# Turning the sixteen layer-0 row sums of a two-layer graph kernel by VectorE square transposes and GpSimd copies instead of TensorE transposes

## The edit

All sixteen layer-0 rows take the way that rows 10 to 14 took: VectorE transposes the 32 x 32 squares of the sums (step 2), GpSimd makes sixteen copies of 32 x 128 into `partial_in`, and the ScalarE copy and the TensorE transposes of layer 0 are gone. The steps of these rows run from 2 to 15 instead of 2 to 12 (rows 0 to 9 and 15) or 3 to 17 (rows 10 to 14). On GpSimd the copies of a row now stand ahead of the store of its partial sums. Two pairs of steps that wait on one another share an index now: VectorE's "stats b" and ScalarE's "std" (11), and VectorE's "norm b" and ScalarE's "x1 hi" (14).

```diff
--- before.py
+++ after.py
@@ -88,36 +88,19 @@
 
 
 ACT_STEPS = {
-    0: {2: "sums", 3: "partial", 4: "scale", 9: "std", 12: "x1 hi"},
+    0: {3: "partial", 8: "scale", 11: "std", 14: "x1 hi"},
     1: {5: "relu a", 6: "relu b", 10: "std", 11: "norm a", 12: "norm b"},
 }
 DVE_STEPS = {
-    0: {3: "inverse", 5: "y", 6: "stats a", 7: "stats b", 9: "rstd", 10: "norm a", 11: "norm b", 12: "x1 lo"},
+    0: {2: "squares", 7: "inverse", 9: "y", 10: "stats a", 11: "stats b", 12: "rstd", 13: "norm a", 14: "norm b",
+        15: "x1 lo"},
     1: {2: "add", 3: "x1", 6: "y", 7: "stats a", 8: "stats b", 9: "vare", 10: "rstd"},
 }
-PE_STEPS = {0: {1: "turn"}, 1: {2: "turn"}, "moved": {}}
-
-MOVED_ROWS = range(10, BLOCKS - 1)
+PE_STEPS = {0: {}, 1: {2: "turn"}}
+TAIL = 13
+
 SQUARE = 32
 SQUARES = P // SQUARE
-ACT_STEPS["moved"] = {3: "partial", 10: "scale", 14: "std", 17: "x1 hi"}
-DVE_STEPS["moved"] = {5: "squares", 9: "inverse", 11: "y", 12: "stats a", 13: "stats b", 14: "rstd", 15: "norm a",
-                      16: "norm b", 17: "x1 lo"}
-
-
-def kind(r):
-    return "moved" if r in MOVED_ROWS else ROWS[r][0]
-
-
-def turned_before(r):
-
-    return sum(1 for q in range(r) if q not in MOVED_ROWS)
-
-
-def moved_before(r):
-    return sum(1 for q in range(r) if q in MOVED_ROWS)
-
-TAIL = 13
 
 
 LAST_ROW = len(ROWS) - 1
@@ -129,7 +112,8 @@
 
 def steps_due(steps, p):
 
-    return [(r, steps[kind(r)][p + 1 - ROW_END[r]]) for r in range(LAST_ROW) if p + 1 - ROW_END[r] in steps[kind(r)]]
+    return [(r, steps[ROWS[r][0]][p + 1 - ROW_END[r]]) for r in range(LAST_ROW)
+            if p + 1 - ROW_END[r] in steps[ROWS[r][0]]]
 
 
 def graph_two_layers(nc, adj_tiles, xT, neigh_W, lin_WT, w_nodes, W_agg, partials, out):
@@ -202,7 +186,8 @@
         h_ps = ctx.enter_context(nc.psum_tensor("h_ps", [P, 2, TILE_CHUNKS, 2, FEAT], F32))
         acc_partial = [h_ps[:, 1, 2 * n:2 * n + 2, :, :].rearrange("p c w f -> p (c w f)") for n in range(2)]
 
-        moved_v = partial_in[:, :].rearrange("p (s f) -> p s f", s=SUBS)
+        moved = partial_in[:, :].rearrange("p (s f) -> p s f", s=SUBS)
+        squares = sumT[:, :].rearrange("p (s n) -> p s n", s=SUBS)
         stage_flat = stage[:, :, :].rearrange("p s f -> p (s f)")
         part_flat = part[:, :, :].rearrange("p s f -> p (s f)")
         y_flat = [b[:, :, :].rearrange("p s f -> p (s f)") for b in y]
@@ -256,12 +241,11 @@
         lo_made = sem("lo_made")
         hi_used = sem("hi_used")
         tile_used = sem("tile_used")
-        sum_copied = sem("sum_copied")
+        squares_made = sem("squares_made")
+        squares_moved = sem("squares_moved")
         sum_added = sem("sum_added")
         partial_copied = sem("partial_copied")
         turned_made = sem("turned_made")
-        squares_made = sem("squares_made")
-        squares_moved = sem("squares_moved")
         part_made = sem("part_made")
         deg_made = sem("deg_made")
         inv_made = sem("inv_made")
@@ -325,28 +309,27 @@
             pool.wait_ge(ident_zero, 1)
             nc.gpsimd.affine_select(out=ident[:, :], in_=ident[:, :], compare_op=ALU.not_equal, fill=1.0, base=0,
                                     pattern=[[-1, FEAT]], channel_multiplier=1).then_inc(ident_made, 1)
-            for n in range(BLOCKS - FIRST_SHARING):
-                pool.wait_ge(partial_copied, n + 1)
-                pool.dma_start(partials[n, :, :], stage_flat).then_inc(partial_stored, 16)
-                r = n + FIRST_SHARING
-                if r in MOVED_ROWS:
-
-                    pool.wait_ge(squares_made, moved_before(r + 1))
-                    pool.wait_ge(part_made, r)
-                    squares = sumT[:, :].rearrange("p (s n) -> p s n", s=SUBS)
-                    for feats in range(SQUARES):
-                        fr = slice(feats * SQUARE, (feats + 1) * SQUARE)
-                        for some in range(SQUARES):
-                            nr = slice(some * SQUARE, (some + 1) * SQUARE)
-                            done = nc.gpsimd.tensor_copy(moved_v[nr, :, fr], squares[fr, :, nr])
-                    done.then_inc(squares_moved, 1)
+            for b in range(BLOCKS):
+
+                if b:
+                    pool.wait_ge(part_made, b)
+                pool.wait_ge(squares_made, b + 1)
+                for feats in range(SQUARES):
+                    fr = slice(feats * SQUARE, (feats + 1) * SQUARE)
+                    for some in range(SQUARES):
+                        nr = slice(some * SQUARE, (some + 1) * SQUARE)
+                        done = nc.gpsimd.tensor_copy(moved[nr, :, fr], squares[fr, :, nr])
+                done.then_inc(squares_moved, 1)
+                if b >= FIRST_SHARING:
+                    n = b - FIRST_SHARING
+                    pool.wait_ge(partial_copied, n + 1)
+                    pool.dma_start(partials[n, :, :], stage_flat).then_inc(partial_stored, 16)
             pool.wait_ge(partial_stored, 16 * (BLOCKS - FIRST_SHARING))
             for i, b in enumerate(LAYER1_ROWS):
                 if shared(b):
 
                     pool.wait_ge(sum_added, i)
-                    if i == 1:
-                        pool.wait_ge(part_made, BLOCKS - 1)
+                    pool.wait_ge(part_made, BLOCKS)
                     pool.dma_start(partial_in[:, :], partials[b - FIRST_SHARING, :, :]).then_inc(partial_loaded, 16)
                 if i:
                     before = LAYER1_ROWS[i - 1]
@@ -385,14 +368,7 @@
             def finish(r, step):
                 layer, b, _ = ROWS[r]
                 i = r - BLOCKS
-                if step == "sums":
-                    act.wait_ge(tile_used, ROW_END[r])
-                    if r:
-                        act.wait_ge(turned_made, turned_before(r))
-                    if r - 1 in MOVED_ROWS:
-                        act.wait_ge(squares_moved, moved_before(r))
-                    nc.scalar.copy(sumT[:, :], acc[r % 2][:, :]).then_inc(sum_copied, 1)
-                elif step == "partial" and shared(b):
+                if step == "partial" and shared(b):
                     act.wait_ge(tile_used, ROW_END[r])
                     if b > FIRST_SHARING:
                         act.wait_ge(partial_stored, 16 * (b - FIRST_SHARING))
@@ -402,12 +378,11 @@
                     if r:
                         act.wait_ge(y_made, r)
                     for s in range(SUBS):
-                        sums = moved_v if r in MOVED_ROWS else turned_v
-                        done = nc.scalar.activation(part[:, s, 0:LAST], sums[:, s, 0:LAST], ACT.Copy,
+                        done = nc.scalar.activation(part[:, s, 0:LAST], moved[:, s, 0:LAST], ACT.Copy,
                                                     scale=inv_deg[:, s:s + 1])
                     done.then_inc(part_made, 1)
                 elif step in ("relu a", "relu b"):
-                    act.wait_ge(turned_made, turned_before(r + 1))
+                    act.wait_ge(turned_made, i + 1)
                     act.wait_ge(y_made, r)
                     for s in (0, 1) if step == "relu a" else (2, 3):
                         done = nc.scalar.activation(part[:, s, :], turned_v[:, s, :], ACT.Relu,
@@ -528,22 +503,22 @@
                 if step == "squares":
                     dve.wait_ge(tile_used, ROW_END[r])
 
-                    dve.wait_ge(turned_made, turned_before(r))
-                    dve.wait_ge(squares_moved, moved_before(r))
+                    if r:
+                        dve.wait_ge(squares_moved, r)
                     nc.vector.transpose(sumT[:, :], acc[r % 2][:, :]).then_inc(squares_made, 1)
                 elif step == "inverse":
-                    if r in MOVED_ROWS:
-                        dve.wait_ge(squares_moved, moved_before(r + 1))
-                    else:
-                        dve.wait_ge(turned_made, turned_before(r + 1))
+                    dve.wait_ge(squares_moved, r + 1)
                     if r:
                         dve.wait_ge(part_made, r)
-                    nc.vector.tensor_scalar(deg1[:, :], (moved_v if r in MOVED_ROWS else turned_v)[:, :, LAST], 1.0, None, ALU.add).then_inc(deg_made, 1)
+                    nc.vector.tensor_scalar(deg1[:, :], moved[:, :, LAST], 1.0, None, ALU.add).then_inc(deg_made, 1)
                     dve.wait_ge(deg_made, b + 1)
                     nc.vector.reciprocal(inv_deg[:, :], deg1[:, :]).then_inc(inv_made, 1)
                 elif step == "add":
                     dve.wait_ge(tile_used, ROW_END[r])
-                    dve.wait_ge(turned_made, turned_before(r))
+                    if i:
+                        dve.wait_ge(turned_made, i)
+                    else:
+                        dve.wait_ge(squares_moved, BLOCKS)
                     if shared(b):
                         dve.wait_ge(partial_loaded, 16 * sum(1 for c in LAYER1_ROWS[:i + 1] if shared(c)))
```

(27 more changed lines are left out.)

## The program it belongs to

```python
def _L0_gnn_ref(features, adj, neigh_W, lin_W):
    h = features @ neigh_W.T
    deg = adj.sum(axis=1, keepdims=True) + 1.0
    h = adj @ h / deg
    return jnp.concatenate([features, h], axis=-1) @ lin_W.T

def _L1_gnn_ref(X, A_hat, w, W_agg):
    agg = jax.nn.relu(jnp.matmul(jnp.matmul(A_hat, X), W_agg))
    s = jax.nn.sigmoid(w)[:, None]
    return s * agg + (1.0 - s) * X

x = _layernorm(x + _L0_gnn_ref(x, adj, L0_gnn_neigh_W, L0_gnn_lin_W))
x = _layernorm(x + _L1_gnn_ref(x, adj, L1_gnn_w, L1_gnn_W_agg))
```

## Baseline

| | before |
|---|---|
| time, median of 3 (lowest, highest) | 1455.38 us (1454.85, 1460.02) |
| time of the profiled execution, its span | 1456.1 us, 1454.3 us |
| TensorE busy | 1444.4 us (99%) |
| VectorE, ScalarE, GpSimd busy | 1047.8 us (72%), 889.6 us (61%), 83.2 us (6%) |
| granted TensorE clock | 0.999 |
| TensorE share of the chain that ended last | 98% |
| VectorE subtraction of one tile (L621), mean | 2291 ns |
| ScalarE cast of one tile (L463), mean | 1915 ns |
| tile load, issue to landing, median | 6.0 us |

### One profiled run, no edit

One profiled execution on the slowest core, in us unless ns is written; L12 is line 12 of the kernel. 1 busy time (PEld: TensorE's weight loads), 2 busy tenths in 40 slices (PEclk: granted clock), 3 DMA queues, 4 the chain that ended last, 5 costly groups with the idle time before them and its releaser, 6 DMA issues.

```text
span 1454.3 us, 16488 instructions
## 1 busy us (share of the span) xinstructions
PE 1444.4 (99%) x6530; PEld 1200.0 (83%) x6530; DVE 1047.8 (72%) x761; ACT 889.6 (61%) x725; POOL 83.2 (6%) x135
## 2 busy tenths in 40 slices
PE   9999999999999999999999999999999999999998
PEld 8878888888888888888888888888888888888886
DVE  6898787676574755646464656445988989998998
ACT  7777666556464454535354535335778778777876
POOL 0000000000000000002030303010000000000000
PEclk9999999999999999999999999999999999999999
DMA  9899997787685766757575757567999999999990
GB/s 355 291 354 357 340 376 298 276 341 292 251 331 206 296 241 258 263 207 273 204 285 207 276 195 295 188 255 302 422 420 407 390 395 388 393 403 392 386 379 34
DMA packets 65596, 444.40 MB, mean 306 GB/s; under 512 B 7728, under 2 KB 8368, under 8 KB 13552
## 3 DMA queue, kind: packets, MB, share of 16 engines
q1 hardware_dynamic: 61488, 431.32, 77.6%
q0 software_dynamic: 3600, 11.80, 2.2%
q10 hardware_dynamic: 432, 0.23, 0.1%
HBM read 435.19 MB, written 8.13 MB: 305 GB/s over the span
## 4 chain that ended last, share of the span: by engine, by line
PE 98%; DVE 1%; ACT 1%; DMA 0%; issue 0%; ACTq 0%; DVEq 0%
PE acc L788 25%; PE acc L769 25%; PE acc L770 25%; PE h_ps L788 7%; PE h_ps L769 7%; PE h_ps L770 7%; PE h_ps L693 2%; PE turned L710 1%; DVE adj_lo L621 0%; PE turned L705 0%; DMA w_sb<-w_nodes 0%; ACT adj_hi L463 0%; PE acc L728 0%; ACT L457 0%; PE acc L736 0%
## 5 line engine op out<-in xcount | busy, mean ns | idle before, releaser
L621 DVE TENSOR_TENSOR adj_lo<-ring,adj_hi 128x2048 fp32r<-128x2048 f32 x303 | 693.9, 2291 | 354.7 <-ACT adj_hi L463 353.7
L463 ACT CAST adj_hi<-ring 128x2048 fp32r<-128x2048 f32 x303 | 580.3, 1915 | 472.8 <-PE h_ps L770 274.0
L769 PE MATMUL acc<-adj_hi,h 128*128 128x512 f32 x1020 | 398.2, 390 | 0.2 <-ACT adj_hi L463 0.2
L770 PE MATMUL acc<-adj_hi,h 128*128 128x512 f32 x1020 | 397.2, 389 | 0.0
L788 PE MATMUL acc<-adj_lo,h 128*128 128x512 f32 x1020 | 273.3, 390 | 0.4 <-DVE adj_lo L621 0.4
L621 DVE TENSOR_TENSOR adj_lo<-late_ring,adj_hi 128x2048 fp32r<-128x2048 f32 x103 | 235.8, 2289 | 32.3 <-ACT adj_hi L463 31.5
L769 PE MATMUL acc<-adj_hi,x_hi 128*128 128x512 f32 x604 | 236.5, 392 | 0.0
L463 ACT CAST adj_hi<-late_ring 128x2048 fp32r<-128x2048 f32 x103 | 197.3, 1916 | 63.5 <-PE acc L770 50.3
L770 PE MATMUL acc<-adj_hi,x_lo 128*128 128x512 f32 x604 | 235.1, 389 | 0.0
L788 PEld LDWEIGHTS acc<-adj_lo,h 128*128 128x128 f32 x1020 | 191.0, 188 | 41.8 <-DVE adj_lo L621 2.2
L769 PEld LDWEIGHTS acc<-adj_hi,h 128*128 128x128 f32 x1020 | 191.5, 188 | 39.8 <-ACT adj_hi L463 0.6
(11 more groups left out here) (92 smaller groups left out, 506.7 us busy)
## 6 DMA issues: line engine op xcount, KB each, us to landing
ring<-adj_tiles SPq DMA_DIRECT2D x303, 1024.0 KB, 6.0
late_ring<-adj_tiles SPq DMA_DIRECT2D x103, 1024.0 KB, 7.8
x_cols<-xT SPq DMA_DIRECT2D x16, 256.0 KB, 7.5
partials<-stage POOLq DMA_DIRECT2D x15, 256.0 KB, 3.9
partial_in<-partials POOLq DMA_DIRECT2D x15, 256.0 KB, 7.0
out<-stage POOLq DMA_DIRECT2D x15, 256.0 KB, 6.5
ring<-adj_tiles SPq DMA_DIRECT2D x2, 512.0 KB, 7.3
setup<-lin_WT SPq DMA_DIRECT2D x1, 128.0 KB, 2.3
```

The lines of the kernel that those rows point to most:

```text
L463: nc.scalar.copy(adj_hi[:, p % HI_BUFS, :], raw(slot)).then_inc(hi_made, 1)
L621: nc.vector.tensor_tensor(adj_lo[:, p % LO_BUFS, :], raw(PLACES[p][0]), adj_hi[:, p % HI_BUFS, :].bitcast(F32), ALU.subtract).then_inc(lo_ ...
L769: nc.tensor.matmul(bank_[:, :], feat_hi[:, chunk + k, :], hi, start=(first and k == 0), stop=False)
L770: done = nc.tensor.matmul(bank_[:, :], feat_lo[:, chunk + k, :], hi, start=False, stop=(p == LAST_JOB and k == TILE_CHUNKS - 1))
```

## Forecast, written ahead of the run

TensorE, busy 99% of the span, was taken to bound the kernel. 1455.4 - 6.6 (transposes) + 20 (copies) + 21 (shared indices) = 1490 us, 8 times in 10 between 1468 and 1508; slower by over 0.5% 0.89.

## Measured

New time over old: 1.0192, so slower.

The changed kernel takes 1484.34 us (median of 6, 1483.23 to 1485.59) against 1455.64 us before, a ratio of 1.0192 (95% interval 1.0178 to 1.0206). It is slower by 28.7 us.

What follows compares the result with a forecast made beforehand.

Steps and rivals of the forecast that it cites:

- TensorE sets the time, and only its own work or a new wait of it counts: Whole kernel: TensorE is busy 99% of the span, so only its work or a new wait moves the end.
- The 44 transposes give back 6.6 us: On TensorE: the change takes away 44 transposes, 6.6 us, all on the path.
- Sixteen copies do not fit beside the subtractions: Behind plain tiles, rows 0 to 7 and 15: VectorE waits 3 us at the inverse, TensorE loses about 20 us together.
- ScalarE's std waits for stats b: At index 11: ScalarE waits behind the subtraction, then casts 1.92 us; TensorE loses about 1.8, in full at rows 0, 1, 15.
- x1 hi waits for norm b: At index 14: ScalarE waits, makes x1 hi (0.62) and casts; about 2.9 us more, in full at rows 0, 1, 15.
- Shared tiles (24 matmuls instead of 12) hide the rest: Steps sharing indices 11 and 14: outside rows 0, 1, 15 and partly 2 to 4 and 14, shared tiles hide the loss.
- The other side: Copies slip in beside subtractions, leads of 0.9 to 1.5 us swallow the shared steps: 1449 us; within 0.5% had 0.05.

## Afterwards

### Why the prediction was right, and which of its terms were too large

The kernel became 28.7 us slower for two causes, less 5.3 us that TensorE saved on its transposes. The main cause is two pairs of steps in which ScalarE waits for VectorE at the same place behind a tile (std for stats b, x1 hi for norm b): with ScalarE's std and x1 hi moved one place further, and nothing else altered, the kernel took 1466.06 us instead of 1484.34, 18.3 us less. The other cause, of nearly the same size, is GpSimd's copies, which stand still while VectorE subtracts: with one copy a row instead of sixteen it took 1469.24 us, 15.1 us less. With both edits it took 1454.5 us, and the kernel before 1456.1.

The forecast was 1490 us, within 5.7 us of the 1484.34 measured. Below, what a term cost is told by the starts of TensorE's tiles in the two traces.

- **TensorE sets the time, and only its own work or a new wait of it counts.** Right. VectorE and ScalarE are busy no greater share of the span than before (71% and 60%, before 72% and 61%), and still the span grew by 27.4 us. The tiles that lost anything lost 33.6 us together. 23.1 us are waits of TensorE that the trace shows, for casts and subtractions, 38 in number. The rest, some 10 us, agrees with 0.28 us around each wait, an estimate from the rows: a matmul counts as busy for 0.39 us where the next starts after 0.23, and the first two behind a wait start 0.34 us apart (121.06 and 121.40 us).
- **The 44 transposes give back 6.6 us.** The sign was right, the size a little large: start to start, eleven rows gain 0.46 to 0.50 us each, 5.3 us. The 6.6 us were busy time, 0.6 us for the four transposes of a row; start to start, a turning costs less.
- **Sixteen copies do not fit beside the subtractions, so VectorE waits at the inverse (its first step that needs them) and TensorE loses 2 to 3 us a row, 20 us in all.** The mechanism was right. A copy takes 0.29 us alone, but each of the 76 that began while a subtraction ran lasted until 0.15 us behind its end, 2.2 to 2.4 us. With the five subtractions beside the copies cut from 2048 to 64 columns no copy took over 0.36 us. The Trainium skill, page "SBUF — State Buffer", section "Who interferes with whom", says that a VectorE instruction with two SBUF inputs contends with a GpSimd instruction that reads SBUF. By that rule the trace agrees: nine copies are touched in 2.83 us without a subtraction, and two in 2.29 us with one. The size was the mis-sized term of the sum: 14.4 us, not 20. Of the nine rows turned behind plain tiles, only two lost over 2 us (2.5 and 2.2), six lost 1.2 to 1.5, and one 1.0. The prediction had taken VectorE's wait as 3 us everywhere, as if only its gaps of 1.3 us, room for four or five copies of 0.29 us, let copies through. In fact two ended for each subtraction and gap, one just behind the subtraction and one in the rest of the gap. Behind the first row seven had ended when VectorE came to its wait of 2.82 us. Behind the second it was ten, with a wait of 1.84 us: there the copies began at 133.30 us and the next subtraction only at 133.87, so two were through as it began, and no two subtractions stood back to back, as behind the first row (two in 4.64 us). TensorE lost 2.5 and 1.5 us by these waits, so it was spared 0.3 us of each.
- **ScalarE's std waits for stats b and costs 1.8 us a row.** The price was right: 1.9 to 2.0 us. The reach was larger than foreseen: in full behind rows 0 to 3 and 15 and 1.5 us behind row 4, where the prediction had it in full behind rows 0, 1 and 15 alone; 11.4 us in all.
- **x1 hi waits for norm b and costs 2.9 us more.** Right in kind, too large: 2.1 us behind rows 0 and 15, 1.6 and 1.9 behind rows 1 and 14, nothing behind the others, 7.8 us in all. The chain is as foreseen: VectorE's subtraction, norm b, 0.62 us for x1 hi, 1.9 us of cast, and only then the next subtraction. By TensorE's starts the late cast cost 1.5 us, and the late subtraction behind it 0.6. The two terms together had been put at 21 us and measured 19.2; that they came so close is in part luck, as a reach too small and a price too large offset each other.
- **Shared tiles (24 matmuls instead of 12) hide the rest.** Right: the steps of rows 8 to 13 lose nothing anywhere, and as the shared tiles move forward in the order, x1 hi costs nothing from row 2's on, std nothing from row 5's and the copies nothing from row 8's, until plain tiles come again behind rows 14 and 15. ScalarE still waits there (2.8 us for stats b behind row 8) and VectorE too (1.84 us for the copies), but TensorE does not.
- **The other side (copies slip in, leads swallow the shared steps, 1449 us).** The lead of a subtraction over its use, 0.9 us by the prediction, did not swallow the waits: of VectorE's 1.84 us it took 0.3. With both causes taken away the kernel took 1454.5 us: even then the 5.3 us would not all have come through, as 2.7 us were lost anew in rows 2 to 6, where ScalarE waited 20.2 us for tile loads that before had cost it 4.8 us (170 to 320 us of the span). Why the loads landed later there stays open.

Losses overlapped less than the prediction feared and added up nearly plainly: 14.4 at the inverse, 11.4 at std and 7.8 at x1 hi less 5.3 make 28.3 us. Of the std loss 1.3 us went away with fifteen of the sixteen copies, and 2.2 us with the short subtractions.

### What to carry to other kernels

When two in-order engines pass work to each other inside a pipeline, look at which of them runs ahead. Here ScalarE casts a tile before VectorE subtracts it, so a step of ScalarE that waits for a step of VectorE needs a place further back: one place was worth 18.3 us, with no work moved between engines. The other way round sharing cost nothing: with std and x1 hi moved, VectorE's rstd and x1 lo stood at the same places as the steps of ScalarE that they wait for, the trace shows no wait of theirs in layer 0, and indices 10 to 15 lost 0.0 us. Look at the tightest stretch and not at the average. VectorE was busy 71% of the span, but 84% of a plain tile (2.29 of 2.72 us), and GpSimd's copies got two done for each 2.72 us there, where alone they take 0.29 us each. Before moving work to an engine that looks free (GpSimd, 6% busy), count how much of it fits between the instructions that it collides with, up to the step that needs it.

### What the runs showed of the hardware

- GpSimd's 32 x 128 float32 copy takes 279 to 292 ns when VectorE makes no subtraction, up to 364 ns beside one of 64 columns, and up to 2409 ns when it starts beside one of 2.29 us. VectorE's subtraction of 2048 columns does not get longer by it (2289 ns on average and 2324 at most, with 80 copies instead of 256 2291 and 2424). In these traces the loser is the copy.
- The four transposes of 128 x 128 float32 between two tiles cost TensorE 0.49 us from start to start, of which 0.36 in the tile ahead of them and 0.13 behind.
